# An early-fusion block on one core: first batch in a new order, the mask between the score matmuls, inverse roots in nine steps

## The chip, the cores and the metric

One core of a Trainium2 chip runs the whole program. The metric is the device time of one execution in microseconds (us), lower is better. TensorE multiplies matrices, VectorE, ScalarE and GpSimd do the elementwise work, SyncE (SP) issues DMAs. ScalarE and GpSimd can issue DMAs too, each on a queue of its own.

## What is computed

Four batches of an image x (5 channels, 128 x 128) and of 512 text rows of 256 numbers. In short:

```python
h = layernorm_rows(patchify(x, 8) @ W) * gamma      # 256 tokens of 320 numbers -> 256
h = concatenate([h, txt])                           # 768 rows of 256
# attention, 16 heads of 64, causal over the 768 rows
t = rmsnorm(layernorm(h)) * norm_w
q, k, v = t @ Wq, t @ Wk, t @ Wv
p = softmax(causal_mask(q @ k.T / 8))
h = h + (sigmoid(t @ Wg) * (p @ v)) @ Wout
# 8 experts; each takes its 192 best rows of a batch
s = softmax(layernorm(h) @ gate_w)
y = gelu(rows @ w1[e]) @ w2[e]
out = h.at[picked rows].add(y * s[picked rows])
```

Everything is float32 in and out. Both layernorms subtract the mean and divide by the root of the variance plus 1e-5.

## The kernel before

**Precision.** A float32 product is made of three matmuls: a high part (rounded by ScalarE or a cast) and a low part (the difference, a subtraction on VectorE or GpSimd) on each side, `hi*hi + lo*hi + hi*lo` (`three_terms`, L745). So nearly every result that TensorE leaves in PSUM is evacuated twice: ScalarE copies it to the high part, then VectorE subtracts that from PSUM for the low part and frees the bank. In attention scores and weighted values the parts are float16.

**The four batches and the steps.** Attention runs in 32 steps `n`, a pair of heads each, 8 steps a batch (`first_head(n)` and `second_head(n)` on every engine). The work of the neighbouring batches is dealt out by hand over these steps: `coming(n, 4)` makes the next batch's image tokens, normalises them and the text rows, `coming(n, 5)` takes the inverse roots and normalises again, `coming(n, 6)` transposes; `VALUES_AT` says in which slot (letters "a" to "f") a value piece of the next batch is projected. `routed(n, p)` does the output layernorm and the router of the batch before. The order within each engine is written out and nothing reorders it. The engines meet by counted semaphores; the two PSUM banks `pj_b` are handed out in the order of `pj_numbers()`, and a fill waits until VectorE has freed the fill two before it.

**A step.** For each head TensorE makes the query-key products once for the row maxima (`max_piece`, L772; VectorE masks them and takes the maximum, L1507), transposes the six maxima (`turn_maxima`, L783), ScalarE writes them as a row (`max_row`, L1232), and SP moves that row under the queries (L513). Then `score_piece` (L787) makes the scores again, transposed, in six pieces of up to 512 columns: one matmul on 128 rows (L796), one on 65 rows, which also subtracts the maximum (L798), and, where a piece meets the diagonal, one of 128 columns that adds the mask (L801). ScalarE takes two exponentials of each piece (L1228, L1229), GpSimd the low part (`low_part`, L662), and `weigh_values` (L806) multiplies with the values. `project(n + 2, i)` makes queries and keys two steps ahead in four pieces; ScalarE's and VectorE's halves `cut` are spread over partitions and copies by twelve SP DMAs of 96 KB (`spread`, L497), six for the queries and six for the keys.

**Start.** SP loads ten shifted image slices and the text (L492 to L495); the image lies in `img` in three shifts, 40 rows each, so that 64 taps of a patch become 3 matmuls of up to 120 rows (`project_tokens`, L856). GpSimd issues the value weights (1 MB), the gate weights, five more image slices, and the query and key weights, 1 MB each (L628 to L633), then writes constants, then cuts the query and key weights of pairs 0 and 1 (`split_pair`, L649). ScalarE's queue carries gamma, the token weights, `norm_w` and `gate_w` (L1414 to L1421). VectorE cuts the value weights (`split_staged`, L2007), waits for the tokens, takes their statistics (`token_moments`), the inverse root in 11 small instructions (`root_step`, L1575: a guess from the bits, then three Newton steps), normalises, takes statistics of all six row tiles (`moments`, `variance`), a second root, and writes `xn` (`normed_x`). TensorE then transposes (`turn_x`, L869), projects queries and keys of pair 0 (`project`), makes value pieces 0 and 1 (`VALUES_FIRST`), waits for all twelve spreads, makes the maxima of head 0, projects pair 1, and step 0 begins (L1118 to L1139). The remaining four value pieces of the first width are made in step 0, slots "a" to "d". At the end of step 0 VectorE cuts the output weights, 2048 columns (L1985 of the `second_head`), which GpSimd has loaded over the staged value weights (L712).

## Time and profile before

| | |
|---|---|
| median of 3 runs | 1165.09 us |
| lowest and highest | 1159.72, 1169.31 us |
| the profiled execution's own time | 1163.34 us |
| its span in the profile | 1161.5 us |
| mean granted TensorE clock | 0.978 |
| busy: TensorE, VectorE, ScalarE, GpSimd | 1040.3, 825.8, 704.5, 653.9 us |

Times in the rows are microseconds from the start of the span, unless a mean says ns. In the timeline and in the chain the first number is the start, the second the duration. L12 is line 12 of the kernel before. PE is TensorE (PEld its weight loads), DVE VectorE, ACT ScalarE, POOL GpSimd, SP SyncE; a q behind a name means its instruction or DMA queue. A matmul's duration holds its way through the array, so the distance between starts tells what each adds.

### The profile page before, as it was taken

What the parts mean: (1) busy time and instruction counts of PE and PEld (TensorE: products, weight loads), DVE (VectorE), ACT (ScalarE), POOL (GpSimd) and SP (SyncE); (2) the same over time, 40 slices, a digit from 0 to 9 for tenths busy, and PEclk for the clock granted to TensorE, in tenths of its full rate; (3) what the DMA queues carried; (4) which work ended last, traced back from release to release, by engine and by line L of the source; (5) the groups of instructions that cost most, each with busy time, mean ns of one, the idle gap of its engine ahead of it and who ended that gap; (6) DMA issues with size and microseconds to landing.
All of it is one profiled execution on the core that took longest, in us unless ns stands there. A gap on an engine that the chain in (4) does not pass through costs nothing.

```text
span 1161.5 us, 27118 instructions
## 1 busy us (share of the span) xinstructions
PE 1040.3 (90%) x10244; PEld 891.7 (77%) x10244; DVE 825.8 (71%) x2369; ACT 704.5 (61%) x1616; POOL 653.9 (56%) x666
## 2 busy tenths in 40 slices
PE   1468998999999899999999998999889999799996
PEld 0346886788778678878777786877689999799996
DVE  2547668777866977786797899888765799366551
ACT  0236765667656576665656665566775777386762
POOL 4027664567655557655556664556825787554433
PEclk9988999999999999999999999999999999899998
DMA  7133331113341113333213112223325656565552
GB/s 177 52 71 60 71 84 42 43 42 83 78 113 44 43 46 75 65 86 87 53 40 78 43 42 70 70 64 99 89 92 164 190 137 163 162 161 147 160 136 28
DMA packets 85416, 103.07 MB, mean 89 GB/s; under 512 B 19782, under 2 KB 78550, under 8 KB 85286
## 3 DMA queue, kind: packets, MB, share of 16 engines
q1 hardware_dynamic: 66960, 78.72, 25.2%
q0 software_dynamic: 10576, 17.13, 7.6%
q10 hardware_dynamic: 7750, 5.49, 2.2%
q8 instruction: 81, 1.33, 0.5%
q14 instruction: 49, 0.40, 0.1%
HBM read 50.67 MB, written 12.73 MB: 55 GB/s over the span
## 4 chain that ended last, share of the span: by engine, by line
PE 65%; DVE 18%; DMA 5%; ACT 4%; issue 4%; POOL 2%; SPq 1%; POOLq 0%; DVEq 0%; ACTq 0%
PE pj_b L750 29%; PE mx_b L750 5%; PE st_b L750 5%; PE mx_b L778 5%; PE st_b L796 4%; PE st_b L798 4%; DVE mx_b L1518 3%; PE o_b L822 3%; PE o_b L826 3%; PE o_b L824 3%; DMA img<-in_x 2%; DVE mx L1521 2%; PE tr_b L837 2%; PE pj_b L865 1%; PE st_b L801 1%
## 5 line engine op out<-in xcount | busy, mean ns | idle before, releaser
L667 POOL TENSOR_TENSOR p_lo<-p,p_hi 128x512 f16<-128x512 f32 (+1 forms) x384 | 396.3, 1044 | 313.9 <-ACT p_hi L1229 311.6
L1228 ACT ACTIVATE p<-st_b 128x512 f32<-128x512 f32 (+1 forms) x384 | 207.6, 541 | 142.0 <-PE o_b L826 72.2
L1229 ACT ACTIVATE p_hi<-st_b 128x512 f16<-128x512 f32 (+1 forms) x384 | 208.4, 543 | 0.0
L1518 DVE CUSTOM_DVE_ANT_0 mx_b<-mx_b,mask_q 128x128 f32<-128x128 f32 (+3 forms) x384 | 164.0, 466 | 19.7 <-PE mx_b L778 19.3
L798 PE MATMUL st_b<-query_max,key_max 65*128 65x512 f16 (+3 forms) x512 | 155.7, 310 | 0.0
L796 PE MATMUL st_b<-query_both,key_both 128*128 128x512 f16 (+3 forms) x512 | 149.1, 310 | 5.0 <-DMA query_max<-m_row 3.5
L822 PE MATMUL o_b<-v_hi,p_hi 128*128 128x65 f16 x1344 | 141.5, 196 | 8.4 <-DVE heads_out L1543 4.8
L778 PE MATMUL mx_b<-key_both,query_both 128*128 128x512 f16 (+3 forms) x512 | 127.3, 315 | 22.3 <-DVE mx L1518 12.7
L822 PEld LDWEIGHTS o_b<-v_hi,p_hi 128*128 128x128 f16 x1344 | 124.4, 99 | 28.8 <-DVE heads_out L1543 12.3
L824 PE MATMUL o_b<-v_lo,p_hi 128*128 128x64 f16 x1344 | 140.7, 194 | 0.0
L826 PE MATMUL o_b<-v_hi,p_lo 128*128 128x65 f16 x1344 | 140.6, 195 | 0.0
L698 POOL DMA_INDIRECT out<-ys,ids x48 | 81.8, 1705 | 77.9 <-ACT ys L1339 64.8
L826 PEld LDWEIGHTS o_b<-v_hi,p_lo 128*128 128x128 f16 x1344 | 124.5, 98 | 0.0
L824 PEld LDWEIGHTS o_b<-v_lo,p_hi 128*128 128x128 f16 x1344 | 124.5, 99 | 0.0
L750 PE MATMUL pj_b<-w_hi,hT_hi 128*128 128x256 f32 x384 | 109.6, 285 | 5.2 <-DVE w_lo L480 3.7
L750 PE MATMUL pj_b<-w_hi,hT_lo 128*128 128x256 f32 x384 | 108.1, 282 | 0.0
L750 PE MATMUL pj_b<-w_lo,hT_hi 128*128 128x256 f32 x384 | 108.1, 282 | 0.0
L750 PE MATMUL pj_b<-xT_hi,wp_hi 128*128 128x384 f32 x256 | 98.8, 386 | 1.5 <-DVE xT_lo L1655 1.3
L1521 DVE TENSOR_REDUCE mx<-mx_b 128x1 f32<-128x512 f32 x128 | 86.5, 684 | 14.6 <-PE mx_b L778 13.2
L750 PE MATMUL pj_b<-xT_lo,wp_hi 128*128 128x384 f32 x256 | 87.8, 343 | 0.0
L750 PE MATMUL pj_b<-xT_hi,wp_lo 128*128 128x384 f32 x256 | 87.4, 342 | 0.0
L1304 ACT ACTIVATE w_hi<-w_raw 128x512 fp32r<-128x512 f32 x128 | 79.5, 635 | 11.0 <-DMA w_raw<-in_L_ffn_w 11.0
(187 smaller groups left out, 2946.4 us busy)
## 6 DMA issues: line engine op xcount, KB each, us to landing
w_raw<-in_L_ffn_w SPq DMA_DIRECT2D x60, 512.0 KB, 4.8
query_both<-cut_q_hi SPq DMA_DIRECT2D x128, 96.0 KB, 2.2
query_max<-cut_q_lo SPq DMA_DIRECT2D x64, 96.0 KB, 2.2
key_both<-cut_k_hi SPq DMA_DIRECT2D x64, 96.0 KB, 2.2
key_both<-cut_k_lo SPq DMA_DIRECT2D x64, 96.0 KB, 2.2
key_max<-cut_k_hi SPq DMA_DIRECT2D x64, 96.0 KB, 2.2
ffn_rows<-xn SPq DMA_DIRECT2D x4, 768.0 KB, 4.5
w_raw<-in_L_ffn_w ACTq DMA_DIRECT2D x4, 512.0 KB, 4.0
```

What stands on the lines that cost most here:

```text
L667: pool.tensor_tensor(p_lo[:, hd, at:at + w], p32[:, e % RING32, 0:w], p_hi[:, hd, at:at + w], ALU.subtract).then_inc(p_lo_done, 1)
L750: mm = pe.matmul(dst, lhs[a], rhs[c], start=first and i == 0, stop=last and i == 2)
L778: mm = pe.matmul(mx_b[:, i % 2, at:at + w], query_both[:, u, hd, q * P:q * P + P], key_both[:, u, hd, k0:k0 + w], start=True, stop=True)
L796: pe.matmul(dst, key_both[:, u, hd, ks], query_both[:, u, hd, q0:q0 + w], start=True, stop=False)
L798: mm = pe.matmul(dst, key_max[0:65, u, hd, ks], query_max[0:65, u, hd, q0:q0 + w], start=False, stop=not diag)
L822: pe.matmul(o_v[:, q, 0:DH + 1], p_hi[:, hd, ps_], v_hi[:, j, head, :], start=first, stop=False)
L824: pe.matmul(o_v[:, q, 0:DH], p_hi[:, hd, ps_], v_lo[:, j, head, :], start=False, stop=False)
L826: mm = pe.matmul(o_v[:, q, 0:DH + 1], p_lo[:, hd, ps_], v_hi[:, j, head, :], start=False, stop=last)
L1228: act.activation(p32[:, e % RING32, 0:w], st_b[:, i % 2, 0:w], ACT.Exp, scale=SCALE)
L1229: act.activation(p_hi[:, hd, at:at + w], st_b[:, i % 2, 0:w], ACT.Exp, scale=SCALE).then_inc(st_free, 1)
L1518: r = dve.tensor_tensor_reduce(scores, scores, mask_q[:, 512 - w:512], 1.0, MASKED, ALU.add, ALU.max, mx[:, hd, col:col + 1])
L1521: r = dve.tensor_reduce(mx[:, hd, col:col + 1], scores, AX.X, ALU.max)
```

## The change

*The start.* The image of the first batch lies in two shifts (40 rows each, shift 4), so four matmuls of 80 rows make a token tile; ten DMAs on SP, followed by the first 256 columns of the query and key weights. The token weights for this layout (`first_w`, over `p_hi`) and the text are issued first on ScalarE's queue. GpSimd issues no load until image and constants have landed, then value and gate weights and the remaining columns of query and key weights. The token weights in three shifts, for the later batches, are loaded by SP in step 0.

*The order of batch 0.* VectorE normalises text tiles 2 to 5 before the tokens (`first_rows`), and after them tiles 0 and 1. Transposes and projections of the second half of the rows (pieces 1 and 3) come before the first half (0 and 2). All six first value pieces, in the order 3, 4, 5, 0, 1, 2, come before step 0. The spreads of pair 0's keys are issued by ScalarE. ScalarE and GpSimd, not VectorE, cut the value weights, GpSimd after `x_ready`. TensorE multiplies constants (`keep_busy`) at five places: 28, 14, 6, 7 and 10 matmuls of 128 x 512. The output weights are cut in 8 pieces of 256 columns in step 1, by ScalarE between exponentials and by GpSimd between low parts; their load is issued after the first head of step 0.

*In every step.* The mask matmul stands between the two score matmuls. *In every batch.* The inverse root takes 9 instructions (its operand scaled by 64/9, one step of higher order and one Newton step). In step 4 the text rows' statistics are taken in the slots `x_tile(0)` to `x_tile(3)` of `second_head`, the means in `x_tile(4)`; `moments` and `variance` treat the two image tiles only.

```diff
@@ constants
-    VALUES_FIRST = (0, 1)
+    VALUES_FIRST = (3, 4, 5, 0, 1, 2)
-        ROOT_STEPS = 11
+        ROOT_STEPS = 9
+        ROOT_SCALE = 64.0 / 9.0
@@ spread: now a helper with the engine, used by SP and ACT
+        def spread(eng, which, n):
+            eng.wait_ge(pj_free, max(PJ["proj", n, 2 * which], PJ["proj", n, 2 * which + 1]) + 1)
...
@@ SP
-                for g in range(SHIFTS - 1):
+                for g in range(2):
                     for c in range(C_IN):
-                        load_image(sp, 0, g, c, img_in_0)
-                load_text(sp, 0, txt_in)
+                        load_first_image(sp, g, c)
+                for i, src in enumerate((Wq, Wkv)):
+                    sp.dma_start((wq_raw, wk_raw)[i][:, :, 0:2 * P],
+                                 src.rearrange("(c p) n -> p c n", p=P)[:, :, 0:2 * P]).then_inc(qk_w_in_0, 16)
-                spread(0, 0)
-                spread(1, 0)
+                spread(sp, 0, 0)
                 max_row(0, 0)
...
                     max_row(n, 1)
+                    if n == 0:
+                        for g in range(SHIFTS):
...
+                            sp.dma_start(tok_w[ROWS * g:ROWS * g + ROWS, 0:taps, :], src).then_inc(tok_w_in, 16)
@@ GpSimd
-                pool.dma_start(stage_v[:, :, HEADS:VCOLS], wv_src[:, :, INNER:2 * INNER]).then_inc(v_w_in, 16)
...
-                pool.dma_start(wk_raw[:], Wkv.rearrange("(c p) n -> p c n", p=P)[:, :, 0:INNER]).then_inc(qk_w_in, 16)
                 pool.memset(ident[:], 0.0)
...
+                pool.wait_ge(img_in_0, 16 * 2 * C_IN)
+                pool.wait_ge(const_in, CONSTS_IN)
+                pool.dma_start(stage_v[:, :, HEADS:VCOLS], wv_src[:, :, INNER:2 * INNER]).then_inc(v_w_in, 16)
+                pool.dma_start(stage_v[:, :, 0:HEADS], Wg.rearrange("(c p) n -> p c n", p=P)).then_inc(v_w_in, 16)
+                pool.dma_start(wq_raw[:, :, 2 * P:INNER], wq_src[:, :, 2 * P:INNER]).then_inc(qk_w_in, 16)
+                pool.dma_start(wk_raw[:, :, 2 * P:INNER], wv_src[:, :, 2 * P:INNER]).then_inc(qk_w_in, 16)
+                pool.wait_ge(qk_w_in_0, 32)
+                split_pair(0)
+                pool.wait_ge(x_ready, 1)
+                pool.wait_ge(v_w_cut, 1)
+                pool.tensor_tensor(wv[1][:], stage_v, wv[0][:], ALU.subtract).then_inc(v_w_cut, 1)
+                split_pair(1)
                 pool.wait_ge(qk_w_in, 32)
...
                             low_part(n, hd, i)
+                            if n == 1 and NPIECE * hd + i < PAIRS:
+                                k = NPIECE * hd + i
+                                pool.wait_ge(o_w_hi, k + 1)
+                                pool.tensor_tensor(wo[1][:, k, :], stage_o[:, k, :], wo[0][:, k, :],
+                                                   ALU.subtract).then_inc(o_w_cut, 1)
+                        if n == 0 and hd == 0:
+                            pool.wait_ge(v_w_cut, 2)
+                            pool.dma_start(stage_o, Wout.rearrange("(k p) n -> p k n", p=P)).then_inc(o_w_in, 16)
@@ TensorE
+                        if diag:
+                            pe.matmul(st_b[:, i % 2, at:at + P], ident_b[:], mask_k[:], start=False, stop=False)
                         mm = pe.matmul(dst, key_max[0:65, u, hd, ks], query_max[0:65, u, hd, q0:q0 + w],
-                                       start=False, stop=not diag)
-                        if diag:
-                            mm = pe.matmul(st_b[:, i % 2, at:at + P], ident_b[:], mask_k[:],
-                                           start=False, stop=True)
+                                       start=False, stop=True)
...
+                def keep_busy(count):
+                    for _ in range(count):
+                        pe.matmul(st_b[:, 0], ident_b[:], mask_q[:], start=True, stop=True)
                 pe.wait_ge(consts, 3)
+                keep_busy(28)
                 pe.wait_ge(const_in, CONSTS_IN)
-                pe.wait_ge(img_in_last, 16 * C_IN)
-                pe.wait_ge(img_in_0, 16 * C_IN * (SHIFTS - 1))
+                pe.wait_ge(img_in_0, 16 * 2 * C_IN)
                 for t in range(NTI):
                     project_tokens(0, t)
-                for i in range(4):
+                for i in (1, 3):
                     turn_x(0, i)
+                keep_busy(14)
                 pe.wait_ge(pj_free, PJ["x", 0, 3] + 1)
-                for i in range(4):
+                for i in (1, 3):
                     project(0, i)
-                for i in VALUES_FIRST:
+                keep_busy(6)
+                for i in (0, 2):
+                    turn_x(0, i)
+                keep_busy(7)
+                pe.wait_ge(pj_free, PJ["x", 0, 2] + 1)
+                for i in (0, 2):
+                    project(0, i)
+                for i in VALUES_FIRST[:4]:
                     value_piece(0, i)
+                keep_busy(10)
                 pe.wait_ge(spread_q, SPREAD)
                 pe.wait_ge(spread_k, SPREAD)
                 for i in range(NPIECE):
                     max_piece(0, 0, i)
+                for i in VALUES_FIRST[4:]:
+                    value_piece(0, i)
+                turn_maxima(0, 0)
                 for i in range(4):
                     project(1, i)
-                turn_maxima(0, 0)
@@ ScalarE
+                    if n == 1 and NPIECE * hd + i < PAIRS:
+                        k = NPIECE * hd + i
+                        act.wait_ge(o_w_in, 16)
+                        act.activation(wo[0][:, k, :], stage[:, D * k:D * k + D], ACT.Copy).then_inc(o_w_hi, 1)
...
-                for i in range(4):
+                for i in (1, 3):
                     x_hi(0, i)
-                for i in range(4):
+                act.wait_ge(v_w_in, 32)
+                act.activation(wv[0][:].rearrange("p c n -> p (c n)"), stage[:], ACT.Copy).then_inc(v_w_cut, 1)
+                for i in (1, 3):
                     project_hi(0, i)
+                for i in (0, 2):
+                    x_hi(0, i)
+                for i in (0, 2):
+                    project_hi(0, i)
+                spread(act, 1, 0)
                 for i in VALUES_FIRST:
                     value_hi(0, i)
+                max_row(0, 0)
                 for i in range(4):
                     project_hi(1, i)
-                max_row(0, 0)
@@ VectorE
                     elif k == 1:
                         r = dve.tensor_scalar(y.bitcast(U32), y.bitcast(U32), -1.0, ROOT_START, ALU.mult, ALU.add)
-                    elif k % 3 == 2:
+                    elif k in (2, 6):
                         r = dve.tensor_tensor(z, y, y, ALU.mult)
-                    elif k % 3 == 0:
-                        r = dve.scalar_tensor_tensor(out=z, in0=z, scalar=-0.5, in1=a, op0=ALU.mult, op1=ALU.mult)
+                    elif k == 3:
+                        r = dve.tensor_tensor(z, z, a, ALU.mult)
+                    elif k == 4:
+                        r = dve.scalar_tensor_tensor(out=z, in0=z, scalar=-10.0 / 3.0, in1=z, op0=ALU.add, op1=ALU.mult)
+                    elif k == 5:
+                        r = dve.scalar_tensor_tensor(out=y, in0=z, scalar=5.0, in1=y, op0=ALU.add, op1=ALU.mult)
+                    elif k == 7:
+                        r = dve.scalar_tensor_tensor(out=z, in0=z, scalar=-0.5 / ROOT_SCALE, in1=a, op0=ALU.mult,
+                                                     op1=ALU.mult)
...
+                        if t4 is not None and NTI + t < NT:
+                            text_moments(t4, NTI + t)
+                        elif t4 is not None and NTI + t == NT:
+                            text_variance(t4)
...
-                    if n == 0:
-                        split_staged(wo, stage_o, o_w_in, 16, o_w_cut)
...
-                split_staged(wv, stage_v, v_w_in, 32, v_w_cut)
+                dve.wait_ge(txt_in, 16)
+                first_rows((2, 3, 4, 5), 0).then_inc(x_first, 1)
                 dve.wait_ge(const_in, CONSTS_IN)
                 for t in range(NTI):
                     token_moments(0, t)
...
+                for i in (1, 3):
                     x_lo(0, i)
+                first_rows((0, 1), at + 2).then_inc(x_ready, 1)
+                for i in (1, 3):
                     project_lo(0, i)
-                for i in VALUES_FIRST:
+                for i in (0, 2):
+                    x_lo(0, i)
+                for i in (0, 2):
+                    project_lo(0, i)
+                for i in VALUES_FIRST[:4]:
                     value_lo(0, i)
```

## Rows read from the trace of the kernel before

**Rows 1.** The page, part 1: busy us, share of the span, instructions.

```profile
PE 1040.3 (90%) x10244; PEld 891.7 (77%) x10244; DVE 825.8 (71%) x2369; ACT 704.5 (61%) x1616; POOL 653.9 (56%) x666
```

**Rows 2.** The chain that ended last, 0 to 110 us: start, duration, what.

```profile
4.54 21.39 DMA img<-in_x
26.06 5.50 PE pj_b L865 x12
...
36.74 2.07 DVE stats L1624 x6
...
41.60 0.18 DVE rt L1588
41.80 2.04 DVE xn L1645 x6
...
60.98 2.15 DMA key_max<-cut_k_hi
...
73.40 1.84 DMA query_max<-m_row
...
84.20 1.74 DMA query_max<-m_row
...
101.15 1.12 PE mx_b L778 x2
```

**Rows 3.** A window (busy us and instructions by engine), and VectorE's groups.

```profile
382.00:410.00 28.00, 24.77 (x269) 19.50 (x267) 25.84 (x83) 15.29 (x35) 14.75 (x17) 1.00 0.18 44
...
L1586 DVE SCALAR_TENSOR_TENSOR rt<-rt 128x6 f32<-128x6 f32 (+1 forms) x36 | 11.3, 313 | 0.3
```

**Rows 4.** TensorE in order of time, and a window (clock third from the end).

```profile
51.12 0.53 PE L750 MATMUL pj_b<-xT_hi,wp_hi 128*128 128x384 f32 x1
51.44 0.53 PE L750 MATMUL pj_b<-xT_hi,wp_lo 128*128 128x384 f32 x1
...
427.56 0.38 PE L798 MATMUL st_b<-query_max,key_max 65*128 65x512 f16 x1
...
428.07 0.34 PE L750 MATMUL pj_b<-xT_hi,wp_lo 128*128 128x384 f32 x1
428.25 0.35 PE L750 MATMUL pj_b<-xT_lo,wp_hi 128*128 128x384 f32 x1
...
438.56 0.39 PE L778 MATMUL mx_b<-key_both,query_both 128*128 128x512 f16 x1 [0.45 <-DVE mx L1518]
...
438.91 0.28 PE L750 MATMUL pj_b<-wo_hi,aT_lo 128*128 128x256 f32 x1
...
66.00:68.00 2.00, 1.96 (x7) 1.52 (x8) 1.84 (x6) 0.00 (x0) 0.00 (x0) 0.50 0.00 0
```

**Rows 5.** DMA queues, 2 to 4 us (SP q1, ScalarE q10); one issue, us to landing.

```profile
q10 hardware_dynamic: 217, 0.20, 43.3%
q1 hardware_dynamic: 218, 0.10, 18.7%
...
stage<-in_L_attn_Wout POOLq DMA_DIRECT2D x1, 1024.0 KB, 6.0
```

**Rows 6.** The timeline: GpSimd's last early load and last constant, a spread's issue.

```profile
6.74 0.73 POOL L633 DMA_DIRECT2D wk_raw<-in_L_attn_Wkv  x1
...
9.90 0.28 POOL L646 TENSOR_SCALAR_AFFINE_SELECT mask_k<-mask_k 128x128 bf16<-128x128 bf16 x1
...
59.70 0.60 SPq L511 DMA_DIRECT2D key_both<-cut_k_hi  x1
```

**Rows 7.** TensorE in order of time: the second batch's tokens, six matmuls.

```profile
167.91 1.75 PE L865 MATMUL pj_b<-tok_w,img 120*128 120x256 f32 x6
```

**Rows 8.** GpSimd's groups by line: busy us, mean ns.

```profile
L659 POOL TENSOR_TENSOR wp_lo<-wk_raw,wp_hi 128x256 fp32r<-128x256 f32 x32 | 23.3, 729 | 0.0
```

**Rows 9.** The timeline at the end of step 0: VectorE and GpSimd.

```profile
98.08 2.36 DVE L2011 TENSOR_TENSOR wo_lo<-stage,wo_hi 128x2048 fp32r<-128x2048 f32 x1
98.25 2.46 POOL L656 CAST wp_hi<-wk_raw 128x256 fp32r<-128x256 f32 x1
```

More of the change, by code:

```diff
@@ L339, in values_at @@
             b = n // PAIRS + (1 if p >= PAIRS - 2 else 0)
-            return [(b, i) for i in VALUES_AT.get((p, slot), ()) if b < B]
+            return [(b, i) for i in VALUES_AT.get((p, slot), ()) if b < B and (b > 0 or i not in VALUES_FIRST)]
         def out_couple(n):
@@ L431, in load_image, with load_first_image @@
             eng.dma_start(img[r:r + PATCH, :, 0:IMG - g], src[:, :, g:IMG]).then_inc(done, 16)
+        def load_first_image(eng, g, c):
+            r, left = ROWS * g + PATCH * c, FIRST_TAPS * g
+            src = x[0:1, c].rearrange("a (g q) w -> (a q) g w", q=PATCH)
+            eng.dma_start(img[r:r + PATCH, :, 0:IMG - left], src[:, :, left:IMG]).then_inc(img_in_0, 16)
         def load_text(eng, b, done):
@@ L435, in load_text @@
             eng.dma_start(h_of[b % 2][:, NTI:NT, :], src).then_inc(done, 16)
+        def spread(eng, which, n):
+            eng.wait_ge(pj_free, max(PJ["proj", n, 2 * which], PJ["proj", n, 2 * which + 1]) + 1)
+            u = n % 2
+            both, one = (query_both, query_max) if which == 0 else (key_both, key_max)
+            hi, lo = cut[which]
+            done = spread_q if which == 0 else spread_k
+            for hd in range(2):
+                half = slice(DH * hd, DH * hd + DH)
+                if which == 0:
+                    moves = [(both[0:64, u, hd], hi), (both[64:128, u, hd], hi), (one[0:64, u, hd], lo)]
+                else:
+                    moves = [(both[0:64, u, hd], hi), (both[64:128, u, hd], lo), (one[0:64, u, hd], hi)]
+                for dst, src in moves:
+                    eng.dma_start(dst, src[half, :]).then_inc(done, 16)
         def unit(layer, j):
@@ L490, in _ @@
             def _(sp):
-                for g in range(SHIFTS - 1):
+                for g in range(2):
                     for c in range(C_IN):
-                        load_image(sp, 0, g, c, img_in_0)
-                load_text(sp, 0, txt_in)
-                def spread(which, n):
-                    sp.wait_ge(pj_free, PJ["proj", n, 2 * which + 1] + 1)
-                    u = n % 2
-                    both, one = (query_both, query_max) if which == 0 else (key_both, key_max)
-                    hi, lo = cut[which]
-                    done = spread_q if which == 0 else spread_k
-                    for hd in range(2):
-                        half = slice(DH * hd, DH * hd + DH)
-                        if which == 0:
-                            moves = [(both[0:64, u, hd], hi), (both[64:128, u, hd], hi), (one[0:64, u, hd], lo)]
-                        else:
-                            moves = [(both[0:64, u, hd], hi), (both[64:128, u, hd], lo), (one[0:64, u, hd], hi)]
-                        for dst, src in moves:
-                            sp.dma_start(dst, src[half, :]).then_inc(done, 16)
+                        load_first_image(sp, g, c)
+                for i, src in enumerate((Wq, Wkv)):
+                    sp.dma_start((wq_raw, wk_raw)[i][:, :, 0:2 * P],
+                                 src.rearrange("(c p) n -> p c n", p=P)[:, :, 0:2 * P]).then_inc(qk_w_in_0, 16)
                 def max_row(n, hd):
@@ L858, in project_tokens @@
                     bank = pj_empty(("tok", b, t))
-                    if b:
-                        pe.wait_ge(img_in, 16 * IMG_DMAS * b)
+                    if b == 0:
+                        gr = GRID // NTI
+                        for k in range(FIRST_TAPS):
+                            lhs = img[0:2 * ROWS, gr * t:gr * t + gr, k:IMG:PATCH]
+                            mm = pe.matmul(bank[:, 0:D], lhs, first_w[0:2 * ROWS, k, :],
+                                           start=k == 0, stop=k == FIRST_TAPS - 1)
+                        mm.then_inc(pj_full, 1)
+                        return
+                    pe.wait_ge(img_in, 16 * IMG_DMAS * b)
+                    pe.wait_ge(tok_w_in, 16 * SHIFTS)
                     for k in range(TAPS):
@@ L872, in turn_x @@
                     bank = pj_empty(("x", b, i))
-                    if i == 0:
+                    if b == 0 and half == 1:
+                        pe.wait_ge(x_first, 1)
+                    elif i == 0:
                         pe.wait_ge(x_ready, b + 1)
@@ L2035, in _ @@
                 join_maxima(0, 0)
+                for i in VALUES_FIRST[4:]:
+                    value_lo(0, i)
                 for i in range(4):
```

167 lines of the change are left out of this document (106 added, 61 removed).

## The prediction

> **What bounds the kernel now.** The page comes first. TensorE is busy for 1040 us of a span of 1161.5 us and VectorE for 826 us [rows 1], so on the whole TensorE sets the pace, and the 120 us in which it does nothing are what can be had cheaply. Where these lie is read from the chain that ended last, in order of time [rows 2]. Until 26.06 us it is one wait, for the image. From there to 75.29 us, when the first score matmul starts, it goes back and forth between engines on one batch, with nothing beside it: tokens, two normalisations, transposes, the projections, twelve DMAs that spread queries and keys (the last lands at 63.13), maxima, one DMA of the maxima. Two more gaps follow, a DMA to 85.94 and then nothing until 101.15. After that the windows show TensorE busy for 24.8 of 28 us even in a stretch where VectorE, with 25.8, paces it [rows 3]. So: a cheap stage of 101 us, then 740 us of attention near TensorE's bound, then the experts, which the change hardly touches.
>
> The clock has to be read beside this. Two projection matmuls of 384 columns stand 0.32 us apart at 51.1 us and 0.18 us apart at 428 us; the granted clock is 0.50 in the window 66 to 68, shortly after the wait that ended at 63.27 [rows 4]. Those are the levels 1.2 and 2.4 GHz; the column knows nothing of the first 52 us, but the spacing there is that of the lower level.
>
> **The first batch, step by step.** I follow the new order and set it against the old time of each milestone.
>
> *Tokens start: 26.06 becomes 12.0, -14.1.* Before, about 5 MB are requested at once. Now the image (0.64 MB, ten DMAs), the first 256 columns of the query and key weights (0.5 MB), the token weights (0.33), text (0.5) and gamma (0.13) go first, 2.1 MB, and GpSimd asks for the rest only after them. In the window 2 to 4 us SP's queue moved 218 packets in 18.7% of 16 engines, ScalarE's 217 in 43.3% [rows 5]: 27 and 64 ns each. Some 1280 image packets and 1200 on ScalarE's queue at these prices are 111 us of one engine, 7 us of sixteen; with a start at 2 us and 1.5 to 2 us at the end, 10.5 to 11 us. In proportion to bytes it would be 12.5; nothing can land before the ten issues are out, about 7. The fillers come between. GpSimd's constants end at 10.18 and the issue of its last DMA ahead of them at 7.47 [rows 6], so without these issues they end near 4. 28 matmuls of 512 columns cost 0.43 us at the low clock and 0.21 at the high one (scaled from 384 columns); some 3 to 5 us at the low one, as at 49 to 52, give 7.7 to 8.5 us, to 12. I take 12.0, ends 10.5 and 14.
>
> *To VectorE's statistics of the second token tile: 5.9 us become 3.3, -2.6.* Eight matmuls of 80 rows instead of twelve; six at the high clock took 1.75 us [rows 7], so 2.3 for eight, against 5.5. But VectorE is not free: the text rows (landed near 9) need 4 statistics, 4 means, a root of 9 steps and 4 subtractions, 5.5 us at 0.34 a tile for statistics and for subtractions and 0.20 a root step [rows 2], so it turns to the tokens at 14.6 only. That is the new wait in this step; it costs 0.5.
>
> *To the image rows normalised: 11.9 us become 9.5, -2.4.* Statistics for two tiles instead of six -1.2, means -0.25, subtractions -1.2, four root steps of 0.2 us -0.8; two low parts of the transposed text, 0.65 each, now stand in between, +1.3; the rest is rounding. Ready at 24.7 instead of 43.84.
>
> *To the last low part of the projections: 12.6 us become 6.3, -6.3.* Only two transposes and two of the four projections are left behind this point, and twelve matmuls at 0.18 for 0.32 save 1.7 more. Ends near 31.0 instead of 56.4.
>
> *To the first maxima: 6.8 us become 8.0, +1.2.* SP issued the twelve spreads 0.60 us each [rows 6] and the last one needed 2.15 to land. Now SP has six and ScalarE six; the last lands near 31.0+3.6+2.15=36.7. But behind ScalarE's issues stand its evacuations of the value pieces, which TensorE's two banks wait for. GpSimd's low part of the value weights is the other end of this: it waits for the image rows (24.7), and 2080 columns at 0.73 us per 256 [rows 8] are 5.9 us, less if a fixed part is in it (I take 5.5), to 30.2. Their high part on ScalarE comes after a 1 MB load that needs some 6 us from 11 [rows 5]; even at GpSimd's price it ends at 23, in time. The third value piece starts at 35, the fourth ends at 37.5, ten fillers bring 39.3.
>
> The Trainium skill (DMA: Bandwidth & Descriptors, "Issuing engines are not separate DMA queues") says that issuing from several engines saves only the sequencer's time, usually small beside the DMA. Here the row shows 0.60 us an issue, twelve of them, against 2.15 us of landing; by the rule the split would save next to nothing and this step would cost 3.6 us more.
>
> *Maxima to first score: 12.0 us become 10.4, -1.6.* Four projections at the high clock -2.2, the DMA of the maxima hidden behind them -1.9, two value pieces and the order of evacuations +2.5. First score at 49.7 instead of 75.29: -25.6 so far.
>
> *First head of step 0, 10.7 us become 7.9, -2.8.* Four value pieces (0.93 us each) are gone from it, but not all of it comes back: SP still issues twelve spreads of step 1 (7.7 us from 48) and the row of maxima behind them, so the next head starts at 57.6.
>
> *To step 1, 15.2 us become 12.2, -3.0.* VectorE's split of the output weights (2.36 us for its second half at 98.08, and GpSimd's cast beside it takes 2.46 [rows 9]) held TensorE until 101.15 [rows 2]. It is cut in sixteen parts on ScalarE and GpSimd. The low clock of 100.6 to 107 goes with the wait, -2 (0 to -3). The parts, 256 columns each, cost GpSimd 8 times 0.73 [rows 8] and ScalarE at most that in step 1; neither paces the attention, +1 (0 to 4).
>
> The Trainium skill (SBUF — State Buffer, the terms) says that VectorE and GpSimd take a shared port pair for whole instructions and the loser blocks. The 2.46 us beside VectorE's 2.36 agree. By that rule GpSimd's 5.5 us subtraction could hold back VectorE, 1 to 5 us; I expect less, as in its time VectorE reads PSUM with one SBUF input.
>
> Sum of the first batch: -14.1 -2.6 -2.4 -6.3 +1.2 -1.6 -2.8 -3.0 -1.0 = -32.6.
>
> **The rest of the run.** *Mask between the two score matmuls.* From the second score matmul (512 columns) to the second projection matmul behind the mask are 0.51 us; 512+128+384 columns need 0.43. Straight after 512 columns (then 256) the same distance is 0.35 against 0.32 needed [rows 4]. So about 0.05 us are saved where 4-byte weights follow a wide piece, some 50 places: -2. Between half-precision operations the spacing should stay. Ends: -6 (every one of 384 gains 0.015) to +25 (a rival below). *Roots.* Ten later roots lose two steps each, at 0.31 us on average [rows 3]: 6 us of VectorE, half of it where VectorE paces: -3 (0 to -6). *Text statistics* leave the end of the fourth step for gaps earlier in it: -0.6 (-2 to +2).
>
> Total -38.2. The profiled execution took 1163.3 us (1161.5 of span and 1.8 around it): 1125.1. The median of the runs is 1.7 above it, so on its scale 1126.9; I say 1126.
>
> **Rivals.** *(a) The load stays the bound.* If image, text and constants land by bytes (12.5) or later, because short rows keep some engines' queues long, tokens start at 15 to 20 and all moves by 3 to 8: 1129 to 1134. For it: the chain shows images in flight for 21.4 us [rows 2]. Against: GpSimd's 3 MB were beside them. Chance 0.17. *(b) Fillers and in-order queues give time back*: the low clock stays through the fillers or returns in the 3 us wait before the second head, ScalarE's spreads hold back the values more, the port blocks VectorE; 5 to 10 us: 1131 to 1136. Chance 0.16. *(c) More comes back in the attention*, VectorE being the pacing engine at two places per batch: roots -6, mask -5: 1117. Chance 0.12. *(d) The other side: the mask as the middle of a group makes TensorE drain.* If the second score matmul, which writes the columns that the mask has just written, waited for the mask's end (0.22 us of duration against 0.06 of spacing), each of 384 would cost 0.16: +61, sum +25 with the -36 of the rest: 1188. It decides from 0.1 us each. Against: the mask itself follows such a write today and stands at the spacing of its columns. Chance 0.02. *(e) The change doesn't do what it says*: the load is not shortened by its order (+14) and the moved statistics and weight parts cost as much as they free (+15 with the rest of (b)): 1154, within 1%, or a little beyond. Chance 0.04. My own sum (1120 to 1130): 0.49.
>
> The range of 8 in 10 reaches to most of (a), (b) and (c): 1113 to 1140. One per cent, 11.7 us, is about what a measurement of this kernel tells from none: faster 0.94, same 0.03, slower 0.03.
>
> **What would show it.** Right: the first token matmul at 11 to 13 us, image rows normalised near 25, first score near 50, second head near 58, step 1 near 70 with no low clock behind it; projection matmuls spaced 0.18 from the start; score, mask, score spaced by their columns. Wrong: tokens after 15 (the load), 0.32 spacings in the projections (fillers), VectorE instructions of several us near 25 to 30 (the port), a spacing of 0.2 behind the mask.

## The result and the profile after

The changed kernel takes 1148.42 us (median of 4 runs, 1147.04 to 1149.84); the kernel before took 1163.53 beside it. The ratio is 0.9856, interval 0.983 to 0.9881. That is faster by more than one per cent, as expected in kind, but by 15 us where 38 were forecast, and outside the range. The profiled execution took 1147.78 us, its span is 1146.0.

The page, part 1, answers to [rows 1]: TensorE's busy time even rose, by 16 us, and the 65 fillers (19.1 us busy) more than account for it.

```profile
PE 1056.2 (92%) x10313; PEld 901.9 (79%) x10313; DVE 816.4 (71%) x2351; ACT 707.6 (62%) x1626; POOL 655.4 (57%) x670
```

The chain that ended last (start, duration, what) answers to [rows 2]:

```profile
4.57 11.19 DMA img<-in_x
15.89 7.20 PE pj_b L900 x16
23.53 0.44 DVE stats L1679
24.91 5.00 PE st_b L1168 x14
...
38.43 0.57 DVE cut_k_lo L1580
39.02 0.51 ACTq L471
...
42.16 0.82 ACTq L471
...
43.56 0.50 DVE v_lo L1640
44.11 3.73 PE pj_b L787 x12
47.84 2.94 PE st_b L1168 x10
...
67.08 2.44 issue
```

Read it against the forecast: tokens at 15.9 instead of 12.0; sixteen records in 7.2 us instead of 2.3 us for all; then the projections, to 39.0 instead of 31.0. Next come six DMA issues on ScalarE, the values that waited behind them, and fillers, with first maxima at 50.6 instead of 39.3. The image rows took the 9 us that were given to them. The first score starts at 61.1 (49.7 forecast), the first score of the second head at 70.1 (57.6).

Three windows (the clock stands third from the end) show where TensorE ran at the lower of its two levels, 1.2 GHz:

```profile
16.00:24.00 8.00, 7.72 (x19) 5.78 (x19) 0.86 (x3) 1.01 (x3) 5.32 (x8) 0.50 0.76 231
42.00:48.00 6.00, 3.89 (x13) 3.48 (x14) 1.39 (x3) 1.55 (x8) 0.00 (x0) 0.54 0.39 105
70.00:72.00 2.00, 2.00 (x8) 0.83 (x8) 1.25 (x6) 0.74 (x2) 0.64 (x1) 0.50 0.63 153
```

Before each it had stood idle: 2.9 us for the image, 3.9 us for the values, 2.4 us before the second head (the last row of the chain). The fillers had ended at 13.03. In the kernel before, value pieces stood in this last place, TensorE waited only 0.54 us there, and the clock stayed at 1.00 from 84 to 92; no run tests this link:

```profile
85.99 0.39 PE L796 MATMUL st_b<-query_both,key_both 128*128 128x512 f16 x1 [0.54 <-DMA query_max<-m_row]
```

TensorE in order of time answers to [rows 4] for the mask. The four starts are 0.22, 0.06 and 0.22 us apart, so there is no drain, and rival (d) is out:

```profile
61.09 0.38 PE L833 MATMUL st_b<-query_both,key_both 128*128 128x512 f16 x1
61.31 0.22 PE L836 MATMUL st_b<-mask_k,ident_b 128*128 128x128 bf16 x1
61.37 0.38 PE L837 MATMUL st_b<-query_max,key_max 65*128 65x512 f16 x1
61.59 0.38 PE L833 MATMUL st_b<-query_both,key_both 128*128 128x512 f16 x1
```

The port that the prediction feared did not hold VectorE beside the long subtraction of the value weights: its low part, which reads PSUM, took 0.55 us, as elsewhere:

```profile
32.61 4.71 POOL L739 TENSOR_TENSOR wv_lo<-stage,wv_hi 128x2080 fp32r<-128x2080 f32 x1 [11.15 <-DVE xn L2124]
32.92 0.55 DVE L1580 TENSOR_TENSOR cut_k_lo<-pj_b,cut_k_hi 128x384 f16<-128x384 f32 x1
```

In step 1 GpSimd is busy for 18.41 of the 18.50 us from 82.0 on, and VectorE's join of two columns takes 2.93 us, to the moment at which GpSimd's subtractions end:

```profile
82.00:100.50 18.50, 14.27 (x172) 10.11 (x168) 13.56 (x40) 13.44 (x33) 18.41 (x23) 1.00 0.38 76
```

```profile
97.57 0.74 POOL L752 TENSOR_TENSOR wo_lo<-stage,wo_hi 128x256 fp32r<-128x256 f32 x1
97.62 2.93 DVE L1603 TENSOR_TENSOR mx<-mx 128x2 f32<-128x2 f32 x1
98.25 2.28 POOL L688 TENSOR_TENSOR p_lo<-p,p_hi 128x512 f16<-128x512 f32 x2
```

**A ruler for all runs.** Each of the 32 steps has two transposes of maxima (L822; L785 before). I take the first of each step as its mark. The marks of the kernel before are 72.54 (step 0), 92.98 (1), 116.49 (2) and, for the last transpose of all, 828.81; those of the changed one 55.61, 78.45, 101.12 and 811.52. So the lead is 16.9 us at the first mark, 15.4 at step 2 and 17.3 at the end of attention. The experts (332.7 us before, 334.5 after; 331 to 337 over all kernels below) return 1.8.

### The profile page after: what moved, and what is told of

Its sections match the earlier page's. It is cut to its first block, busy times and chain, and to the rows that moved or that the text cites. A ratio compares the mean times of both kernels' runs of the same rounds, so it can differ in the third digit from the quotient of the medians.

```text
span 1146.0 us, 27261 instructions
## 1 busy us (share of the span) xinstructions
PE 1056.2 (92%) x10313; PEld 901.9 (79%) x10313; DVE 816.4 (71%) x2351; ACT 707.6 (62%) x1626; POOL 655.4 (57%) x670
## 3 DMA queue, kind: packets, MB, share of 16 engines
q1 hardware_dynamic: 66846, 78.45, 25.5%
## 4 chain that ended last, share of the span: by engine, by line
PE 66%; DVE 18%; ACT 5%; issue 4%; DMA 3%; POOL 2%; SPq 0%; ACTq 0%; DVEq 0%; POOLq 0%
PE pj_b L787 29%; PE mx_b L787 5%; PE st_b L787 5%; PE mx_b L815 4%; DVE mx_b L1594 4%; PE st_b L833 4%; PE st_b L837 4%; PE o_b L858 3%; PE o_b L862 3%; PE o_b L860 3%; DVE mx L1597 2%; PE tr_b L873 1%; PE st_b L836 1%; POOL p_lo L688 1%; DMA img<-in_x 1%
## 5 line engine op out<-in xcount | busy, mean ns | idle before, releaser
L1594 DVE CUSTOM_DVE_ANT_0 mx_b<-mx_b,mask_q 128x128 f32<-128x128 f32 (+3 forms) x384 | 164.0, 467 | 17.2 <-PE mx_b L815 17.0
L837 PE MATMUL st_b<-query_max,key_max 65*128 65x512 f16 (+3 forms) x512 | 158.0, 309 | 0.0
L858 PEld LDWEIGHTS o_b<-v_hi,p_hi 128*128 128x128 f16 x1344 | 124.7, 99 | 23.5 <-DVE heads_out L1619 12.4
L787 PE MATMUL pj_b<-xT_hi,wp_hi 128*128 128x384 f32 x256 | 100.4, 392 | 0.3 <-DVE cut_q_lo L1580 0.2
```

What stands on the lines that cost most here:

```text
L787: mm = pe.matmul(dst, lhs[a], rhs[c], start=first and i == 0, stop=last and i == 2)
L837: mm = pe.matmul(dst, key_max[0:65, u, hd, ks], query_max[0:65, u, hd, q0:q0 + w], start=False, stop=True)
L858: pe.matmul(o_v[:, q, 0:DH + 1], p_hi[:, hd, ps_], v_hi[:, j, head, :], start=first, stop=False)
L1594: r = dve.tensor_tensor_reduce(scores, scores, mask_q[:, 512 - w:512], 1.0, MASKED, ALU.add, ALU.max, mx[:, hd, col:col + 1])
```

## The experiments

Medians, and marks from each profiled execution (the tokens' start; the marks of steps 0, 1, 2; the time from the mark of step 2 to the last transpose):

| kernel | median us | ratio, interval | tokens | step 0 | step 1 | step 2 | rest |
|---|---|---|---|---|---|---|---|
| before | 1163.5 | | 26.1 | 72.5 | 93.0 | 116.5 | 712.3 |
| changed | 1148.4 | 0.9856, 0.983 to 0.9881 | 15.9 | 55.6 | 78.5 | 101.1 | 710.4 |
| e1 | 1150.8 | 0.9878, 0.984 to 0.9917 | 17.4 | 52.9 | 77.2 | 99.8 | 715.5 |
| e2 | 1146.6 | 0.9846, 0.9795 to 0.9897 | 16.2 | 52.6 | 74.5 | 97.2 | 713.2 |
| e3 | 1143.6 | 0.982, 0.9764 to 0.9877 | 14.9 | 51.7 | 74.5 | 94.1 | 710.3 |
| e4 | 1151.5 | 0.9874, 0.9833 to 0.9915 | 16.4 | 56.6 | 79.3 | 101.9 | 714.1 |
| e5 | 1150.9 | 0.9897, 0.9853 to 0.994 | 15.8 | 56.1 | 78.6 | 101.3 | 714.6 |
| e6 | 1153.7 | 0.9911, 0.9881 to 0.9942 | 15.4 | 54.0 | 76.9 | 99.6 | 714.4 |
| e7 | 1149.9 | 0.9881, 0.9829 to 0.9934 | 16.6 | 55.6 | 77.8 | 100.4 | 713.1 |
| e8 | 1143.3 | 0.9812, 0.9773 to 0.9852 | 16.4 | 55.0 | 77.6 | 100.3 | 708.1 |
| e9 | 1146.2 | 0.9836, 0.9809 to 0.9862 | 15.0 | 54.3 | 76.9 | 99.5 | 710.1 |
| e10 | 1140.0 | 0.9782, 0.9754 to 0.981 | 16.1 | 53.7 | 75.6 | 95.2 | 707.1 |
| e11 | 1138.6 | 0.9768, 0.9745 to 0.9791 | 14.6 | 51.4 | 73.7 | 93.6 | 707.5 |
| e12 | 1149.1 | 0.9867, 0.9834 to 0.99 | 17.2 | 56.4 | 78.4 | 101.1 | 710.9 |
| e13 | 1139.6 | 0.9793, 0.9772 to 0.9813 | 16.2 | 52.6 | 75.0 | 94.9 | 707.5 |

Two things scatter between executions of equal code. The image lands earlier or later: e3 has the start of the changed kernel unaltered, and its tokens begin at 14.9 instead of 15.9. And single steps of the rest show a granted clock of 0.93 or 0.94 and are then some 1.5 us longer (step 11: 26.70 us at 1.00, 28.28 at 0.94; step 26 loses 2.5, and step 2, at 0.88 in e2, e7 and e12, 2.4 to 2.8); the profiled executions hold 3 to 7 low steps from step 2 on. So totals of a few us say little here, and the verdicts below rest on marks and on steps at a clock of 1.00.

**e1, more fillers.**

```
-                keep_busy(28)
+                keep_busy(42)
```

> Theory (the clock had fallen before the token matmuls): the 28 fillers of the changed kernel end at 13.03 us, 2.9 us before the image at 15.89; with 42, fourteen more at 0.21 us, they end near 15.97, TensorE has no gap, the granted clock is still high when the tokens begin, and the 16 records of the tokens (0.45 us each at 0.50) take 3.6 to 4.5 us in place of 7.2; image rows and first maxima come 2.5 to 4 us earlier, and the total 2 to 4 us. Rival (what follows waits for VectorE and ScalarE, not for TensorE's clock): the tokens are quicker, but the first maxima come less than 1 us earlier and the total stays within 1 us of the changed kernel's 1148.

TensorE in order of time; below, e3, where the image came 0.41 us after the fillers' end:

```profile
5.39 12.20 PE L1168 MATMUL st_b<-mask_q,ident_b 128*128 128x512 bf16 x42 [5.39 <-POOL mask_k L667]
17.42 3.98 PE L900 MATMUL pj_b<-first_w,img 80*128 80x256 f32 x16
```

```profile
14.89 4.16 PE L900 MATMUL pj_b<-first_w,img 80*128 80x256 f32 x16 [0.41 <-DMA img<-in_x]
```

At the high clock the tokens take 4.0 us against 7.2. The fillers were slower than expected and ran past the load, so the tokens began 1.5 us later and still ended 1.7 earlier; first maxima and the mark of step 0 are 2.7 earlier, as the theory says. At step 1 only 1.3 is left of it. Step 0 gives back the rest: it takes 24.3 us for 22.8, and the clock is 0.50 from 66 to 72, after the wait before the second head. The total gains nothing, against the theory.

**e2, key transfers on SP.**

```
                 spread(sp, 0, 0)
+                spread(sp, 1, 0)
...
-                spread(act, 1, 0)
```

> Theory (ScalarE's six key transfers, issued from 39.0 to 43.0, hold the first value pieces, so that TensorE stands 3.9 us and its clock falls): with them on SP behind the six query transfers, ScalarE copies values from about 40, the 3.9 us stall goes, value pieces end near 44, and the key rows land near 48 to 49 (twelve issues of 0.6 from about 39, then 2): the first maxima begin near 48.5 to 49.5 in place of 50.6, at a clock that is high, total -1 to -3. Rival (the transfers are the bound, and the stall only lay beside it): the first maxima come at 50 or later and the total is the same or up to 2 us longer, for the landing is later by six issues.

The chain of e2, twelve issues on SP, begun at 37.07:

```profile
43.46 0.60 SPq L471
...
44.10 2.16 DMA key_max<-cut_k_hi
...
46.39 0.34 PE mx_b L816 x2
```

First maxima at 46.4 in place of 50.6, although these tokens began 0.3 us later; they ended 0.9 earlier, part of the 4.2. The stall before the third value piece is gone: the fourth ends at 41.5 instead of 47.8. So the theory held, with more than the 1 to 2 us expected. Of the 4.0 us by which step 2 begins earlier than in the changed kernel, step 2, at a clock of 0.88 in this execution, gives back 2.8; the median is 1.8 lower, which the intervals do not tell from nothing. Issuing from two engines had saved SP's 3.8 us and cost more on ScalarE, which had other work. The Trainium skill (DMA: Bandwidth & Descriptors, "Issuing engines are not separate DMA queues") counts such a split as a saving of sequencer time only; the run agrees.

**e3, output weights in two steps.**

```
-                    if n == 1 and NPIECE * hd + i < PAIRS:
-                        k = NPIECE * hd + i
+                    if n in (1, 2) and i % 3 == 0:
+                        k = 4 * (n - 1) + 2 * hd + i // 3
```

> Theory (step 1 gives back some 4 us since GpSimd is busy without a gap from 82.0 to 100.5 and its subtraction blocks VectorE's join of 2.93 us): with four parts of the output weights in step 1 and four in step 2, each step holds half of the extra GpSimd work (2.9 us instead of 5.8), the second maxima of step 1 to the first of step 2 take 10 to 11.5 us instead of 13.4, the lead over the kernel before at step 2 is 17 to 19 us instead of 15.4, and the total is 2 to 3.5 us shorter. Rival (ScalarE's eight copies or other work of the step is what costs, or step 2 has no more room): the lead at step 3 is again 15 to 16 us and the total within 1 us.

The windows between the marks of steps 1 and 2, of the changed kernel and of e3 (GpSimd's busy time is the fifth):

```profile
78.45:101.12 22.67, 17.81 (x218) 13.37 (x219) 15.43 (x43) 15.86 (x40) 19.61 (x24) 1.00 0.34 68
```

```profile
74.48:94.09 19.61, 17.36 (x218) 13.30 (x219) 12.81 (x42) 14.56 (x36) 15.10 (x18) 1.00 0.37 79
...
93.11 0.32 DVE L1603 TENSOR_TENSOR mx<-mx 128x2 f32<-128x2 f32 x1
```

Step 1 is 3.06 us shorter, and the join takes 0.32 us. Step 2 holds the other four parts and takes 22.37 for 21.99. The lead at step 2 is 22.4 us; 3.9 of the 7.0 more than before came from the start, which luck gave. So the weight parts paced step 1. That it was GpSimd's share of them is argued: e3 moved ScalarE's copies too, but ScalarE was busy for 13.44 of the 18.50 us in which GpSimd was busy for 18.41, and the join is short again.

**e4, text last.**

```
-                load_text(act, 0, txt_in)
...
                 act.dma_start(gw[:], ...).then_inc(const_in, 16)
+                load_text(act, 0, txt_in)
```

> Theory (the DMA engines are shared by the two queues and their packets bound the load): with the text's 512 packets behind the constants on ScalarE's queue, the constants land near 12.5 in place of 14.55 and the image near 13.7 in place of 15.76; the tokens begin 1.5 to 2.5 us earlier; the text lands at 13.5 to 15 and its rows are normalised by 20, still before the image rows; total -1 to -2.5. Rival (the image is bound by its own queue): the constants are earlier, the image still lands at 15.5 or later and the total is the same, or longer by up to 1 us where VectorE's text rows now hold the tokens' statistics.

The constants landed 1.3 us earlier (ScalarE's wait for them ended at 13.22 instead of 14.55), the image did not:

```profile
16.44 7.19 PE L900 MATMUL pj_b<-first_w,img 80*128 80x256 f32 x16 [2.71 <-DMA img<-in_x]
```

The rival held. The image is ten transfers, all on SP's queue; the last of its packets ended at 15.47, in the changed kernel at 14.80. Relieving the other queue did not bring them forward.

**e5 to e8, the steady part undone.** e6 puts the mask last again; e7 has eleven root steps; e8 puts the text tiles' statistics back into `moments` and `variance`; e5 does all three.

```
 e6:  pe.matmul(dst, key_max..., query_max..., start=False, stop=not diag)
      if diag: pe.matmul(..., mask_k[:], start=False, stop=True)
 e7:  ROOT_STEPS = 11; ROOT_SCALE = 1.0
 e8:  for t in range(NT): bn_stats / bn_aggr      (no text_moments, text_variance)
```

> The changed kernel with the mask last, eleven-step roots and the text rows' statistics with the image's again: the first batch's changes alone. Theory (the edits of the steady part gave only about 2 us in place of the 5.6 predicted): the lead over the kernel before at step 2 is 14 to 22 us, as the load falls, and from there to the end of attention it stays within 1 us (the changed kernel gains some 2 there), so the total is 0 to 3 us above the changed kernel's. Rival (the steady edits gave nothing or cost): the lead grows by 2 us here as well, or more, and the total is not above the changed kernel's. Second rival (they gave the predicted 5.6, and something else takes it back in every step): the lead falls by 3 us or more between step 2 and the end of attention.

> Only the mask's place undone. Prediction on record: the new place is worth 2 us over 32 steps, some 5 ns on each of 384 masks, which the trace of the changed kernel bears out in form (0.22, 0.06 and 0.22 us between the starts, no drain). Theory: with the mask last the rest of attention loses 1 to 2 us against the changed kernel (lead from step 2 to the end +0 to +1 in place of +2), total +0 to +2. Rival: what the new place wins on TensorE is given back in waits of the next piece, and nothing changes from step 2 on (within 0.5 us).

> Only the inverse roots undone (eleven steps at 313 ns instead of nine). Prediction on record: nine steps are worth 3 us in the rest of the run. Theory: two operations more in each of some 11 roots are 0.6 us of VectorE each, of which those in steps where VectorE is the bound show: +1 to +2 in the rest, +1.2 in the first batch on VectorE's chain (two roots on the path, two operations each of 0.31). Rival: the steps with roots are held by TensorE or ScalarE: under 0.5 us from step 2 on, and the first batch +1.2 alone.

> Only the text statistics undone (the text tiles' statistics and variance in the place of the image's again, at the end of the first head's work). Prediction on record: 0.6 us. Theory: under 1 us, in the three steps that prepare a batch. Rival: moving them into the second head's gaps cost VectorE time where it is the bound, so that undoing them gains 0.5 to 2 us over the three batches.

Lengths of steps (mark to mark, us), all at a clock of 1.00:

| kernel | roots | text | mask | 3 | 10 | 12 | 13 |
|---|---|---|---|---|---|---|---|
| before | 11 | together | last | 22.60 | 25.06 | 26.67 | 27.18 |
| e5 | 11 | together | last | 22.61 | 25.07 | 26.67 | 27.20 |
| e6 | 9 | moved | last | 22.60 | 24.74 | 26.98 | 28.25 |
| e7 | 11 | moved | middle | 22.54 | 24.36 | 26.69 | 27.35 |
| e8 | 9 | together | middle | 22.54 | 24.01 | 26.38 | 26.28 |
| e3 | 9 | moved | middle | 22.53 | 24.03 | 26.68 | 28.21 |

The mask's new place (e6 against e3) is worth 0.07 us in a plain step, 0.3 in one that prepares tokens, 0.7 in steps 10 and 18; over the run about 3.5 (some 17 plain, three, two). The roots (e5 against e8, which differ in the mask too, worth 0.05 in these steps) are worth 0.9 in step 13, 0.8 in 5 and 0.7 in 21; with 0.3 in 10 and in 18 (e7 against e3), 3.0. The move of the text statistics costs 0.3 in steps 4, 12 and 20 and, with nine-step roots, 1.9 in step 13. Why there, the timelines of VectorE and GpSimd tell; first e3, then e8:

```profile
368.77 2.28 POOL L688 TENSOR_TENSOR p_lo<-p,p_hi 128x512 f16<-128x512 f32 x2 [1.59 <-ACT p_hi L1296]
368.81 1.14 DVE L1658 TENSOR_SCALAR rt<-rt 128x6 uint32<-128x6 uint32 x1
...
372.74 1.15 POOL L688 TENSOR_TENSOR p_lo<-p,p_hi 128x512 f16<-128x512 f32 x1 [1.69 <-ACT p_hi L1296]
372.76 1.16 DVE L1666 SCALAR_TENSOR_TENSOR rt<-rt 128x6 f32<-128x6 f32 x1
...
374.85 1.16 POOL L688 TENSOR_TENSOR p_lo<-p,p_hi 128x512 f16<-128x512 f32 x1 [0.95 <-ACT p_hi L1296]
375.04 0.98 DVE L1668 SCALAR_TENSOR_TENSOR rt<-rt 128x6 f32<-128x6 f32 x1
```

```profile
376.23 0.17 DVE L1666 SCALAR_TENSOR_TENSOR rt<-rt 128x6 f32<-128x6 f32 x1
376.49 1.15 POOL L688 TENSOR_TENSOR p_lo<-p,p_hi 128x512 f16<-128x512 f32 x1 [1.97 <-ACT p_hi L1296]
...
377.51 0.16 DVE L1668 SCALAR_TENSOR_TENSOR rt<-rt 128x6 f32<-128x6 f32 x1
```

A root operation of six columns takes 0.16 us when it runs alone. One that starts just after a GpSimd subtraction ends with it: 368.81 + 1.14 is 369.95, and the first of the two subtractions ends at 369.91, half of 2.28 after 368.77. In step 13 the instructions on `rt` keep VectorE busy for 8.22 us in e3 and for 6.75 in e8, which is 1.5 of the 1.9 us. The Trainium skill (SBUF — State Buffer, Terms) describes a port pair that VectorE and GpSimd take for a whole instruction; these rows agree, and so does the 2.93 us join. That the cost of the move is one of alignment is borne out by e7: with two root operations more, step 13 is 0.9 us shorter. It is borne out by step 5 as well, whose code is the same in the kernels that follow: 26.4 us in the changed kernel and in e9, 27.8 in e1 to e4 and in e12, all at 1.00.

So e6's theory held in sign and was too small in size (1 to 2 expected, 3.5 found). Of e7 the theory held only where the text had not moved; beside the moved text fewer root steps lengthened step 13. Of e8 the theory (under 1 us) fell, and the rival's mechanism cost more than its own upper end. e5's lead is 15.2 us at step 2 and 12.9 at the end, a fall of 2.3 where under 1 was expected, of which one more low step than before, step 2, makes 1.3. By the medians the first batch alone makes 12.4 of the 15.1 us, with intervals that overlap.

**e9, e11, e13, the load; e12, no fillers.**

```
 e9:  SP:      image shift 0 (5 DMAs), first_w (2), first query and key weights
      ScalarE: image shift 1 (5), gamma, nw, gw, text
 e10: e2 + e3 + e8
 e11: e10 + e9, and keep_busy(10) -> keep_busy(20)
 e12: no keep_busy at all
 e13: e11, but text ahead of gamma, and gw on a semaphore of its own
```

> The image's second shift goes on ScalarE's queue, first_w on SP's behind the first shift, the text last. Theory (the image's landing at 14.9 to 16.4 us is set by its own queue: it did not move when the text stood behind it): with 3 + 3 transfers on two queues it lands at 11.5 to 13.5, before the 28 fillers end (13.0 to 14.5), so that TensorE has no gap, the clock is high, the 16 token records take 3.8 to 4.2 us, and the first maxima come near 46 instead of 50.6; total -3 to -5 against the changed kernel. Rival (all queues share the DMA engines, and bytes or packets bind): the image again at 15 or later, the first maxima near 50.

> All 65 filler matmuls left out (their results are used by nothing). Theory (a clock of 0.50 is what they prevent): tokens at the low clock as in the profiled run (7.2 us), then the projections of the first pair take twice their time (4.0 us per twelve instead of 2.1), but the 2.9 us of fillers ahead of the first maxima and 1 us ahead of the first projection are gone: first maxima at 48 to 52, total -2 to +2. Rival (the clock is worth more): first maxima at 53 or later and the total +2 to +5.

> Key transfers on SP, output weights in two steps, text statistics together again. Theory (each stands for its own loss: spread 1.5 to 3 in the first batch, step 1 3.1, text statistics 1.0 to 1.9 in steps 5, 13 and 21 and 0.3 in 4, 12 and 20): they add, -8 to -11 against the changed kernel, 1138 to 1141. Rival (the waits overlap and what one frees the next takes): -4 to -6, 1142 to 1145.

> The three of e10, the image on two queues and twenty fillers instead of ten ahead of the first maxima. Theory: a further -3 to -5, 1134 to 1137, first maxima near 42 to 44 at a high clock. Rival: the earlier start is lost again in the wait for spread rows or in a fallen clock: within 1.5 us of e10.

> As e11, but the text stands ahead of gamma on ScalarE's queue, and the router's weights (gw, 8 KB) no longer hold the start: they have a semaphore of their own, waited for before the first logits. Theory (in e9 and e11 the last thing to land was gw, with the waits of ScalarE, GpSimd and TensorE on it, and the late text held VectorE, so that TensorE waited 2.5 and 4.1 us for the token statistics): the tokens begin when the fillers end, 13.5 to 14.5, the wait for the statistics falls to 0.6, and the first maxima come at 42 to 44 in place of 46.4; total -2 to -4 against e11, 1134.5 to 1136.5. Rival (the load as a whole is bound by the engines, so that text ahead delays the image again): tokens at 15 or later, total within 1 us of e11.

TensorE's timeline in e9 and in e13:

```profile
14.97 5.77 PE L903 MATMUL pj_b<-first_w,img 80*128 80x256 f32 x16 [1.00 <-DMA gw<-in_L_ffn_gate_w]
23.24 1.54 PE L926 MATMUL pj_b<-ident,xn 128*128 128x128 f32 x6 [2.50 <-DVE stats L1680]
```

```profile
16.23 5.78 PE L905 MATMUL pj_b<-first_w,img 80*128 80x256 f32 x16 [3.33 <-DMA nw<-in_L_attn_norm_w]
22.20 1.66 PE L928 MATMUL pj_b<-ident,xn 128*128 128x128 f32 x6 [0.18 <-DVE stats L1683]
```

On two queues the image is no longer what lands last; the small constants are, and the late text holds VectorE, so that transposes wait 2.5 us for statistics. With the text ahead (e13) that wait is gone, but the constants land at 16.2. The last image packet ended at 11.50 in e9 and at 11.44 in e13, against 14.80 in the changed kernel: the landing that e9's theory expected came. The tokens still began at 15.0, no earlier than in e3, whose start is that of the changed kernel. So one queue bounds the image, and with two, what stands ahead of the last constant bounds the start. e13's theory failed: it gains nothing over e11.

e12 begins its tokens at 17.2, 1.3 us later than the changed kernel, and first maxima come at 49.4, 1.3 earlier: the mark of step 0 is 0.8 later, and the 65 fillers bought nothing measurable as placed (1149.1 against 1148.4), as the theory expected. What they did buy stands in its timeline: after a wait the projections run at the lower clock, twelve matmuls 0.32 us apart where the changed kernel has 0.17. The fillers ahead of the first maxima, 2.9 us on the chain, take much of that back:

```profile
30.17 0.69 PE L787 MATMUL pj_b<-xT_hi,wp_hi 128*128 128x384 f32 x1 [3.98 <-DVE xT_lo L1749]
```

e10 adds the three losses found: 1140.0. Step 1 takes 19.56 us, step 13 26.25. The gain over the changed kernel is 8.4 us, inside the 8 to 11 expected. e11, at 1138.6 the lowest median, is not told apart from it by its interval: its rival (within 1.5 us of e10) held.

## Why the prediction missed

The measured span lies 22.7 us above the forecast, and five terms failed by more than 3 us each: the load, the token matmuls, the values behind ScalarE's issues, the output weights in step 1, and the text statistics. In the items below the forecast stands first, the measured time second.

**Tokens start (12.0; 15.9): +3.9.** This is rival (a). I priced packets and shared them over sixteen engines; e4 and e9 show that the image's own queue sets its landing. Of the 3.9, 1.0 would have come without the load: the fillers began at 5.4, since the constants ended there and not near 4, and ended at 13.0.

**"Eight matmuls of 80 rows instead of twelve" (3.3; 7.6 to the second tile's statistics): +4.3.** The term mis-sized most. A 4-byte matmul leaves two records: x12 before is six matmuls (three taps, two tiles), x16 now is eight, and the x6 of [rows 7] is three. So the work rose by a third; at the high clock it takes 4.0 to 4.2 us (e1, e3), and at 0.50 the 7.2 seen. The clock was the other half: I let the fillers end with the load at 12, and the image came 2.9 us after their end.

**Image rows (9.5; 9.0) and last low part (6.3; 6.5): -0.3,** though fillers at the low clock (5.0 us) lay on the chain.

**To the first maxima (8.0; 11.6): +3.6.** I named the mechanism, values behind ScalarE's issues, and priced it too low; e2 removes it.

**First maxima to step 1 (30.5; 32.6): +2.1.** The maxima that [rows 2] show at 101.15 start at 83.2. To the first score it was 10.5 for 10.4, through the first head 9.0 for 7.9, and from there 13.2 for 12.2. In the last two lie the wait of 2.4 us before the second head and the clock of 0.50 behind it, which (b) had named.

**Clock and output weights in step 1 (-1.0; +2.6): +3.6.** The lead falls from 17.9 us at 83.2 to 15.4 at step 2. "Neither paces the attention" was wrong: eight parts of 0.73 us on top of low parts of 1.16 us fill GpSimd, and e3 gives 3.1 back. No low clock followed the wait, as predicted (1.00 in the step).

**The rest (-5.6; -0.1): +5.5.** Roots 3.0 for 3.0; mask 3.5 for 2.0. The text statistics, forecast at -0.6, cost 4.4 in the profiled execution (steps 4, 12 and 20 0.3 each; 5, 13 and 21 lengths of 26.36, 29.37 and 26.83 against 26.65, 26.25 and 26.25 in e10; 1.2 of it is the low clock of step 13, which takes 28.2 in e3). What is left, 2.0, is the experts' 1.8 and rounding; the low steps that one kernel has and the other has not (6 and 26 before, 19 and 27 after) nearly cancel. The range I gave that edit, -2 to +2, was too narrow, since I priced VectorE's time and not what runs beside it.

Together: 3.9 + 4.3 - 0.3 + 3.6 + 2.1 + 3.6 for the first batch and 5.5 for the rest: 22.7 us, the span's 15.5 against the 38.2 forecast. Rivals (a) and (b) were each right in kind. I gave each a chance as if one excluded the other, but both came, with the text on top.

## What to carry to other kernels

Before pricing a matmul from an "xN" row, divide the records by the matmuls of the loop. Fillers must outlast the wait they bridge: when they ended 2.9 us early the tokens took 7.2 us, 0.4 early 4.2; but the length of the gap alone does not decide it (5.8 us after 1.0 in e9 and after 3.3 in e13). Work that is moved out of a wait uncovers it. And an operation of 0.16 us on VectorE costs up to 1.2 beside a GpSimd subtraction, so a move "into a gap" is priced by the engine next to it too, and tested in the steps where it lands.

## What the runs showed beyond that

The same 28 fillers took 7.5 to 9.1 us in different executions from the same start at 5.39, as 6 to 14 of them started 0.4 us apart and the others 0.22, and the same transfers let the tokens begin at 14.9 (e3) or 17.2 (e12), so a start-up stage scatters by some us between runs of equal code. Low steps come 3 to 7 times in the rest of a run and mostly cost 1.5 us each; which steps have them differs from kernel to kernel (step 11 in e3, e4, e7, e10 and e12, not in e11 or e13). What sets them off was not tried.
